# A fused pair of convolution layers on one Trainium2 core: two more chunks per image with a computed ninth tap, offsets of two chunks at once, and work moved between engines

## The chip, the core and the metric

The kernel runs on one core of one Trainium2 chip. The metric is the device time of one execution in microseconds (us). The kernel before takes 5768.44 us (median of 3 runs, 5765.39 to 5774.8).

The names of the engines in the profile: PE is TensorE's matmul, PEld its weight load, DVE is VectorE, ACT is ScalarE, POOL is GpSimd (here it does nothing but issue gathers), SP issues the plain DMAs.

## What is computed

Sixteen images of 64 channels and 64x64 pixels go through two residual layers, in float32.

```python
x = x + L0(_gn(x))      # _gn: group norm over pairs of channels
x = x + L1(_gn(x))

# L0: a depthwise 3x3 convolution whose kernels are computed from the image
xh = conv1x1(x, w_in, b_in)                          # 64 -> 128 channels
pooled = mean(xh, axis=(2, 3))
hcx = relu(pooled @ kg_w1.T + kg_b1)
kernels = (hcx @ kg_w2.T + kg_b2).reshape(b, c, 3, 3)
y = depthwise_conv3x3(xh, kernels)                   # padding 1
y = y * tanh(softplus(y))
L0 = conv1x1(y, w_out, b_out)                        # 128 -> 64 channels

# L1: a deformable 3x3 convolution
offset = conv3x3(x, w_off, b_off)                    # 18 channels
mask = sigmoid(conv3x3(x, w_mask, b_mask))           # 9 channels
# for each pixel and each of 9 taps: the four pixels around a displaced
# position are fetched, weighed bilinearly, summed and masked
val = (gather(iy0, ix0) * w00 + gather(iy0, ix0 + 1) * w01
       + gather(iy0 + 1, ix0) * w10 + gather(iy0 + 1, ix0 + 1) * w11) * mask
xd = einsum('bikhw,oik->bohw', val, w_def)           # 64 channels out
z = conv1x1(concat([xd, offset, mask]), w_1x1, b_1x1)
L1 = silu(batch_norm(z))
```

## The kernel before

An image has 8 chunks of 512 pixels. The program is written out by hand for every engine: a loop over images, in it the eight chunks, and in each chunk a list of steps. The engines meet through semaphores, each engine runs its own list strictly in order.

**Sampling (L1 of image b).** For a chunk and a tap k, POOL issues four indirect DMAs (`L493`), each of which fetches for 128 pixels the two pixels side by side in two rows, from a table in HBM to `gat[:, k]`. VectorE multiplies by the weights (`L1301`) and adds the four corners (`L1280`). Two taps make a pair: TensorE transposes the pair (`transposes`, `L663`, four 128x128 matmuls), ScalarE copies it out of PSUM (`L973`), TensorE multiplies it by the taps' output weights (`product`, `L672`) and adds it up in `z_ps`. The offsets and masks themselves enter by `L671`. ScalarE ends the chunk with a Silu (`L982`) and VectorE adds the residual (`finish`, `L1342`). POOL may run ahead of the others by about one chunk: before the taps 0, 2, 4, 6 and 7 of the next chunk it waits (`THROTTLE`) for the transposes of this one, because `gat` exists once.

**The computed ninth tap ("hat").** In the chunks named by `HATS` the ninth tap isn't gathered. Where a computed tap is used, a table of rows of the image (`hat_image`, loaded by SP) is multiplied by a matrix of hat functions. Per chunk: three selector matmuls of offsets and mask into `xh_ps` (`hat_y`, `hat_x`, `hat_mask`), with ScalarE and VectorE turning them into weights, all this during the chunk before; five instructions `hat_select` (`L1328`) on VectorE as the last of the chunk before; then four times (t = 0 to 3) `hat_up` (`L733`, five 128x512 matmuls into `yo_ps`), `hat_post` (`L1335`, VectorE multiplies `yo_ps` by the vertical weights) and `hat_out` (`L739`, or `L682` for the last, into `z_ps`). There is one bank for it, so `hat_up` t+1 waits for `hat_post` t. The eight instructions `hat_rows` on ScalarE make the vertical weights. Before, the chunks 0 to 4 of the images 1 to 15 have a hat, 75 chunks in all.

**Work for later images in the same lists.** While image b is sampled, chunks 0 to 4 also carry the depthwise convolution of image b+1 on VectorE (`convolve`, `L1168` and `L1171`, nine instructions over 1024 columns for two chunks at a time; then a clip to at most 20, `L1174`; `exp`, `ln`, `tanh` on ScalarE; `project` and `residual`), chunk 4 its second group norm (`group_mean`, `group_var`, `normalise`), and chunks 5 to 7 the preparation of its sampling: `to_table` (transposes of the normalised image, copied by ScalarE and stored in the table), `offsets` (six 128x512 matmuls with 41 output rows for a chunk, `L630`; then three ScalarE instructions, `L931`, `L932`, `L934`), `to_pixels` (`L638`, eight small matmuls that turn the offsets of two chunks to pixels on partitions, into `xh_ps`), and `points` (17 VectorE instructions that make indices and weights). `x_stats` to `kernels` and `hidden` (`L553`, eight matmuls) start image b+2.

**The order.** A plan is a tuple of (unit, step): the step is put behind the sampling of that many taps of the chunk. `plan_of` merges the plan of the chunk with `PLAN_HAT` (this chunk's hat) and `PLAN_NEXT_HAT` (the next chunk's). Within a unit the first two entries of `PLAN_HAT` come first, then the chunk's plan, then the rest of `PLAN_HAT`.

## Time and profile before

| | us |
|---|---|
| median of the runs | 5768.44 |
| the profiled execution | 5764.16 |
| its span, first to last instruction | 5762.4 |
| PE busy | 4653.8 (81%) |
| DVE busy | 4582.5 (80%) |
| POOL busy | 4105.2 (71%) |
| ACT busy | 2165.7 (38%) |
| mean granted TensorE clock | 0.833 of full speed |

The chain of work that ended last is put at 57% to PE, 28% to DVE and 6% to POOL. A chunk begins for VectorE with the copy `L1289`, which occurs once a chunk; the starts of these copies cut the trace into chunks and images. A float32 matmul over 512 columns is recorded as two instructions, so `hat_up` appears as 10 and `offsets` of one chunk as 12. POOL's busy time leaves out what lies between two gathers ("issue" in its idle time), so it is busier than its 71% says.

### The profile page before, as it was taken

The numbers are of one execution on the slowest core, as the hardware profiler recorded it, in microseconds if no ns is written. First come the engines' busy times: TensorE is split into PE (matmuls) and PEld (weight loads), VectorE is DVE, ScalarE is ACT, GpSimd is POOL, SyncE is SP. The second block draws the span as 40 slices with busy tenths as digits, with TensorE's granted clock in tenths as the row PEclk, the third lists the DMA queues.
The fourth block names the chain that finished last, engine by engine and source line by source line (L and its number), as shares of the span: only waits on it lengthen the run. The fifth ranks groups of instructions, "written<-read, shape, count | busy, mean of one in ns | idle before, by whom it ended". The sixth has DMA issues, their size and how long they took to land.

```text
span 5762.4 us, 38546 instructions
## 1 busy us (share of the span) xinstructions
PE 4653.8 (81%) x11780; PEld 1745.7 (30%) x11780; DVE 4582.5 (80%) x5064; ACT 2165.7 (38%) x3057; POOL 4105.2 (71%) x4315
## 2 busy tenths in 40 slices
PE   7576888978879788787887878788897887988783
PEld 3122332323323233232332323233232332323231
DVE  5978969789696886969879697886978979688664
ACT  3333434343343433434434344343433434343320
POOL 1777677776767767677776777767777677776776
PEclk8777888978789787888988889788887888978895
DMA  3334353343534435344343443434334353433433
GB/s 97 106 121 132 99 139 109 117 131 104 142 95 131 122 106 138 94 132 118 111 136 94 132 117 114 134 98 139 109 116 130 97 146 101 129 114 106 123 108 101
DMA packets 281823, 675.11 MB, mean 117 GB/s; under 512 B 77119, under 2 KB 116618, under 8 KB 279370
## 3 DMA queue, kind: packets, MB, share of 16 engines
q0 software_dynamic: 206784, 564.93, 33.2%
q1 hardware_dynamic: 74832, 107.71, 7.4%
q8 instruction: 93, 1.52, 0.1%
q14 instruction: 114, 0.93, 0.1%
HBM read 618.23 MB, written 54.12 MB: 117 GB/s over the span
## 4 chain that ended last, share of the span: by engine, by line
PE 57%; DVE 28%; POOL 6%; issue 5%; ACT 2%; DMA 1%; POOLq 0%; DVEq 0%; ACTq 0%; SPq 0%
PE yo_ps L733 15%; PE z_ps L672 8%; PE conv_ps L630 7%; DVE pairs L1280 6%; DVE conv_ps L1171 6%; POOL gat L493 6%; DVE gat L1301 6%; PE yo_ps L630 5%; PE tap_ps L663 4%; PE z_ps L739 4%; PE conv_ps L553 3%; PE z_ps L671 3%; PE xh_ps L638 2%; DVE stat L1197 1%; DVE xb L1195 1%
## 5 line engine op out<-in xcount | busy, mean ns | idle before, releaser
L493 POOL DMA_INDIRECT gat<-patch_table,ixu x4308 | 4097.2, 951 | 1643.5 <-issue 1268.0
L1301 DVE TENSOR_TENSOR gat<-gat,wgt_ps 128x1024 f32<-128x1024 f32 x1077 | 1305.1, 1214 | 553.4 <-DMA gat<-patch_table,ixu 546.6
L733 PE MATMUL yo_ps<-hat_s,hat_image 128*128 128x512 f32 x3000 | 1398.0, 614 | 8.7 <-DVE hat_wy L1335 8.7
L1280 DVE TENSOR_REDUCE pairs<-gat 128x256 f32<-128x1024 f32 x1024 | 1240.2, 1211 | 0.0
L663 PE MATMUL tap_ps<-ident,pairs 128*128 128x128 f32 x2048 | 398.2, 326 | 838.1 <-DVE pairs L1280 838.1
L973 ACT ACTIVATE val<-tap_ps 128x512 f32<-128x512 f32 x512 | 304.6, 595 | 1439.2 <-PE tap_ps L663 1438.2
L733 PEld LDWEIGHTS yo_ps<-hat_s,hat_image 128*128 128x128 f32 x3000 | 562.5, 196 | 821.2 <-issue 734.5
L672 PE MATMUL z_ps<-val,w_pair 128*64 128x512 f32 x1024 | 668.0, 752 | 13.6 <-ACT val L973 13.6
L663 PEld LDWEIGHTS tap_ps<-ident,pairs 128*128 128x128 f32 x2048 | 262.1, 162 | 1217.9 <-DVE pairs L1280 1033.8
L1171 DVE SCALAR_TENSOR_TENSOR conv_ps<-xh,kb,conv_ps 128x1024 f32<-128x1024 f32 x480 | 617.8, 1287 | 12.7
L1335 DVE TENSOR_TENSOR hat_wy<-yo_ps,hat_wy 128x512 f32<-128x512 f32 x300 | 206.6, 689 | 250.7 <-PE yo_ps L733 248.0
L630 PE MATMUL conv_ps<-np,w_om 128*41 128x512 f32 x732 | 400.2, 705 | 0.0
L630 PE MATMUL yo_ps<-np,w_om 128*41 128x512 f32 x804 | 361.4, 599 | 1.5 <-ACT cat L932 1.5
L739 PE MATMUL z_ps<-hat_wy,w_hat 128*64 128x512 f32 x450 | 290.0, 733 | 0.0
L553 PE MATMUL conv_ps<-n_z,w_in 64*128 64x512 f32 x224 | 204.4, 1078 | 87.3 <-DVE n_z L1091 87.3
L1328 DVE SCALAR_TENSOR_TENSOR hat_s<-hat_g,hat_c,xh_ps 128x512 f32<-128x512 f32 x375 | 252.7, 739 | 0.0
L994 ACT ACTIVATE hat_wy<-hat_wy,one_c 128x512 f32<-128x512 f32 x300 | 216.5, 722 | 9.7
L1010 ACT ACTIVATE hat_h<-xh_ps,hat_c 128x512 f32<-128x512 f32 x75 | 51.5, 686 | 427.3 <-PE xh_ps L714 427.3
L992 ACT ACTIVATE hat_wy<-hat_d,hat_c 128x512 f32<-128x512 f32 x300 | 211.9, 706 | 0.0
L672 PEld LDWEIGHTS z_ps<-val,w_pair 128*64 128x64 f32 x1024 | 119.1, 156 | 281.4 <-issue 220.1
L671 PE MATMUL z_ps<-cat,w_cat 41*64 41x512 f32 x256 | 199.0, 868 | 0.0
L714 PE MATMUL xh_ps<-cat,hat_sel 43*128 43x512 f32 x150 | 108.6, 812 | 97.3 <-DVE hat_d L1312 97.3
(219 smaller groups left out, 4304.9 us busy)
## 6 DMA issues: line engine op xcount, KB each, us to landing
gat<-patch_table,ixu POOLq DMA_INDIRECT x4308, 2.7
xb<-in_x SPq DMA_DIRECT2D x31, 1024.0 KB, 9.7
patch_table<-rec SPq DMA_DIRECT2D x120, 256.0 KB, 2.3
hat_image<-patch_table SPq DMA_DIRECT2D x135, 128.0 KB, 4.6
out<-n_z SPq DMA_DIRECT2D x128, 128.0 KB
patch_table<-np SPq DMA_DIRECT2D x2, 1072.5 KB
patch_table<-gat SPq DMA_DIRECT2D x8, 256.0 KB, 2.2
patch_table<-rec SPq DMA_DIRECT2D x16, 97.0 KB
```

The costliest lines, as they stand in the source:

```text
L493: pool.indirect_dma_start(gat[:, k, t * 2 * REC:(t + 1) * 2 * REC], None, table_rows, bass.IndirectOffsetOnAxis(ixu[:, i, k, t:t + 1], 0)) ...
L553: pe.matmul(hidden_ps(n, j)[:, :], w_in[C:, :], n0[C:, j, :], start=True, stop=True).then_inc(xh_mm, 1)
L630: m = pe.matmul((om_ps, yo_ps)[j][0:OM, :], w_om[:, i, :], inner(np1, 0, 128, c * ROWS + 2 * (i // 3), i % 3), start=(i == 0), stop=(i == 5))
L663: m = pe.transpose(tap_ps[p % 2][:, t * 128:(t + 1) * 128], pairs[:, p, t, :] if p < PAIRS else single[:, t, :], ident[:, :])
L671: pe.matmul(z_ps[0:C, :], w_cat[rows, :], cat[rows, span(q % NCH)], start=True, stop=False)
L672: pe.matmul(z_ps[0:C, :], w_pair[:, p, :], val[:, p % 2, :], start=False, stop=False)
L733: m = pe.matmul(hat_sum[:, :], hat_image[:, i, t, :], hat_s[:, i, :], start=(i == 0), stop=(i == HI - 1))
L739: pe.matmul(z_ps[0:C, :], w_hat[:, :], hat_wy[:, t, :], start=False, stop=False).then_inc(hat_used, 1)
L973: act.activation(val[:, p % 2, :], tap_ps[p % 2][:, :], ACT.Copy).then_inc(tap_done, 1)
L1171: dve.scalar_tensor_tensor(acc, src, kb[:, k:k + 1], acc, ALU.mult, ALU.add).then_inc(conv_sum, 1)
L1280: dve.tensor_reduce(total, gat[:, k, :].rearrange("p (t x c h) -> p t c x h", t=TILES, x=2, h=2), mybir.AxisListType.XY, ALU.add).then_inc ...
L1301: dve.tensor_tensor(patch, patch, wk.rearrange("p (n h) -> p n h", h=2).unsqueeze(2).to_broadcast([128, TILES * 2, C, 2]), ALU.mult).then_ ...
```

## The change

- Hats: `HATS` is (1, ..., 7) for the images 1 to 15 and `HATS0` (3, ..., 7) for image 0: 110 chunks in place of 75. Chunk 0 has none any more. `hat_image` is loaded once for every image, behind the store of chunk 6. `hat_post 0` and with it `hat_up 1` stand a unit (or, in chunks 1 to 3, the residual and a third of the convolution) later.
- Offsets of two chunks at once (images 1 to 15): `offsets_two` issues for each of the six weights one matmul for the even chunk to the partitions 0 to 40 of `om_ps` and one for the odd chunk to the partitions 64 to 104 of the same bank. Four calls an image. `to_pixels` writes to `yo_ps` (which `hat_up` uses too), and each waits for the other.
- VectorE gives to ScalarE: the clip (as a Relu of 20 - y, and `exp` takes it back), half of `normalise`, and the eight multiplications of `hidden`, all from image 1 or 2 on.
- VectorE's other work moves: `x_stats` from the chunks 0 to 3 to 5 and 6; `x_mean` to `kernels` from chunk 4 to chunk 7; `points` in two halves of 16 tiles each, in chunks 6 and 7, where one full-width set stood in chunk 7.

```diff
-HATS = (0, 1, 2, 3, 4)
+HATS0 = (3, 4, 5, 6, 7)
+HATS = (1, 2, 3, 4, 5, 6, 7)
...
 PLAN_PREPARE = (
-    ((1, "last_row"), (1, "to_table 0"), (2, "offsets 0"), (3, "to_table 1"), (3, "offsets 1"),
...
+    ((1, "last_row"), (1, "offsets 0"), (2, "to_table 0"), (2, "x_stats 0"), (3, "to_pixels 0"), (3, "to_table 1"), (4, "offsets 1"),
...
-PLAN_HAT = ((1, "hat_rows"), (1, "hat_up 0"), (2, "hat_post 0"), (3, "hat_up 1"), (5, "hat_post 1"), (5, "hat_out 0"), (5, "hat_up 2"),
+PLAN_HAT = ((1, "hat_rows"), (1, "hat_up 0"), (3, "hat_post 0"), (3, "hat_up 1"), (5, "hat_post 1"), (5, "hat_out 0"), (5, "hat_up 2"),
...
 def has_hat(q):
 
-    return NCH <= q < B * NCH and q % NCH in HATS
+    return q < B * NCH and q % NCH in (HATS if q >= NCH else HATS0)
...
@@ TensorE
+            def offsets_two(n, s):
+
+                if s == 0:
+                    pe.wait_ge(np_done, n * 2 + 2)
+                else:
+                    pe.wait_ge(om_done, n * NCH + s * 2)
+                for i in range(6):
+                    for j in range(2):
+                        m = pe.matmul(om_ps[C * j:C * j + OM, :], w_om[:, i, :], inner(np1, 0, 128, (s * 2 + j) * ROWS + 2 * (i // 3), i % 3),
+                                      start=(i == 0), stop=(i == 5))
+                m.then_inc(om_mm, 2)
...
             def to_pixels(n, s):
 
                 pe.wait_ge(om_done, n * NCH + s * 2 + 2)
+                if n > 0 and ups[0]:
+                    pe.wait_ge(hat_scaled, ups[0])
+                if n > 0:
+                    after_px.append(n * NCH + s * 2 + 3)
...
@@ TensorE, hat_up
+                if after_px:
+                    pe.wait_ge(px_done, after_px.pop())
+                ups[0] = HT * h + t + 1
...
@@ ScalarE, hidden
+                if n > 1:
+                    if s == 0:
+                        act.wait_ge(kernel_dve, n * KERNEL_STEPS + 7)
+                    for j in range(2):
+                        act.wait_ge(xh_mm, n * NCH + s * 2 + (j + 1))
+                        act.activation(n0[C:, j, :], xb[C:, n % 2, span(s * 2 + j)], ACT.Identity, bias=mr0[C:, 2:3],
+                                       scale=mr0[C:, 1:2]).then_inc(n0_done, 1)
...
@@ ScalarE, exp
+                    act.wait_ge(conv_sum, (n - 1) * CONV_SUMS + s * KK + KK)
+                    act.activation(u[:, :, :].rearrange("p j c -> p (j c)"), conv2_ps[:, :], ACT.Relu, bias=twenty, scale=-1.0).then_inc(clip, 2)
...
@@ ScalarE
+            def offsets_two(n, s):
+
+                for j in range(2):
+                    offsets(n, s * 2 + j, j)
...
@@ VectorE, convolve
-                if row == 2:
-                    dve.wait_ge(conv_sum, done + KK)
-                    dve.tensor_scalar(uc[:, :, :].rearrange("p j c -> p (j c)"), conv2_ps[:, :], 20.0, None, ALU.min).then_inc(clip, 2)
```

TensorE at the start of chunk 5 of an image (before): `L588` is `last_row`, `L600` `to_table`, `L630` the offsets of one chunk, `L638` `to_pixels`, the rest the taps.

```order
L588 MATMUL xh_ps<-ident,np 97x128 x2
L600 MATMUL conv_ps<-ident,np 128x128 x4
L630 MATMUL conv_ps<-np,w_om 41x512 x6
L663 MATMUL tap_ps<-ident,pairs 128x128 x4
L600 MATMUL conv_ps<-ident,np 128x128 x4
L630 MATMUL yo_ps<-np,w_om 41x512 x6
L600 MATMUL conv_ps<-ident,np 128x128 x4
L663 MATMUL tap_ps<-ident,pairs 128x128 x4
L671 MATMUL z_ps<-cat,w_cat 64x512
L672 MATMUL z_ps<-val,w_pair 64x512
L638 MATMUL xh_ps<-to_px,cat 128x27 x8
```

The same place now: `L765` is `hat_up`, `L602` `last_row`, `L645` the offsets of two chunks, `L612` `to_table`, `L690` the taps' transposes, `L660` `to_pixels`, `L741` `hat_x`.

```order
L765 MATMUL yo_ps<-hat_s,hat_image 128x512 x5
L602 MATMUL conv_ps<-ident,np 97x128 x2
L645 MATMUL conv_ps<-np,w_om 41x512 x12
L612 MATMUL conv_ps<-ident,np 128x128 x4
L690 MATMUL tap_ps<-ident,pairs 128x128 x4
L660 MATMUL yo_ps<-to_px,cat 128x27 x8
L612 MATMUL conv_ps<-ident,np 128x128 x4
L765 MATMUL yo_ps<-hat_s,hat_image 128x512 x5
L645 MATMUL conv_ps<-np,w_om 41x512 x12
L612 MATMUL conv_ps<-ident,np 128x128 x4
L741 MATMUL xh_ps<-cat,hat_sel 128x512
```

`to_pixels` now follows the offsets that it needs at a distance of eight transposes, and the second `hat_up` follows it at a distance of four.

VectorE in the middle of chunk 2 (before): `L1171` is the convolution, `L1174` the clip, `L1335` `hat_post` 1, `L1301` and `L1280` the taps, `L1101` `x_stats`.

```order
L1280 TENSOR_REDUCE pairs<-gat 128x4x64
L1171 SCALAR_TENSOR_TENSOR conv_ps<-xh,kb,conv_ps 128x1024 x3
L1174 TENSOR_SCALAR uc<-conv_ps 128x1024
L1335 TENSOR_TENSOR hat_wy<-yo_ps,hat_wy 128x512
L1301 TENSOR_TENSOR gat<-gat,wgt_ps 128x1024
L1280 TENSOR_REDUCE pairs<-gat 128x4x64
L1301 TENSOR_TENSOR gat<-gat,wgt_ps 128x1024
L1280 TENSOR_REDUCE pairs<-gat 128x4x64
L1101 BN_STATS stat<-xb 64x6 x2
L1335 TENSOR_TENSOR hat_wy<-yo_ps,hat_wy 128x512
```

The same place now (`L1228` convolution, `L1392` `hat_post`, `L1358` and `L1337` the taps).

```order
L1337 TENSOR_REDUCE pairs<-gat 128x4x64
L1228 SCALAR_TENSOR_TENSOR conv_ps<-xh,kb,conv_ps 128x1024 x3
L1392 TENSOR_TENSOR hat_wy<-yo_ps,hat_wy 128x512
L1358 TENSOR_TENSOR gat<-gat,wgt_ps 128x1024
L1337 TENSOR_REDUCE pairs<-gat 128x4x64
L1358 TENSOR_TENSOR gat<-gat,wgt_ps 128x1024
L1337 TENSOR_REDUCE pairs<-gat 128x4x64
L1392 TENSOR_TENSOR hat_wy<-yo_ps,hat_wy 128x512
```

The clip and `x_stats` are gone from between the convolution and `hat_post` 2.

VectorE at the start of chunk 7 now: `L1161` is `x_mean`, `L1294` to `L1300` the first part of `points` for the upper half, at 288 columns.

```order
L1346 COPY wgt_ps<-wgt 128x144
L1358 TENSOR_TENSOR gat<-gat,wgt_ps 128x1024
L1161 BN_AGGR aggr<-stat 64x2
L1294 TENSOR_TENSOR pt<-px,grid 128x288
L1295 TENSOR_SCALAR pt<-pt 128x288
L1297 CAST w<-pt 128x288
L1298 CAST fl<-w 128x288
L1299 TENSOR_TENSOR w<-fl,pt 128x288
L1300 TENSOR_TENSOR fl<-fl,w 128x288
L1358 TENSOR_TENSOR gat<-gat,wgt_ps 128x1024
L1337 TENSOR_REDUCE pairs<-gat 128x4x64
```

Two more parts of `points` (5 and 6 instructions), `x_var` and `x_norm` follow, each behind one more tap, before `hat_post` 0 of this chunk.

## Rows read from the trace of the kernel before

**Rows 1.** Busy time (and instructions) by engine, clock, DMA: chunks 0-7, image 6.

```profile
2614.03:2655.94 41.91, 33.54 (x78) 12.31 (x76) 39.25 (x42) 18.57 (x23) 31.86 (x34) 0.88 0.60 158
2655.94:2703.16 47.22, 37.12 (x85) 13.20 (x84) 43.76 (x47) 19.83 (x25) 35.58 (x39) 0.86 0.36 107
2703.16:2750.67 47.51, 36.86 (x85) 13.20 (x84) 43.77 (x47) 19.84 (x25) 30.38 (x33) 0.86 0.30 91
2750.67:2798.31 47.64, 36.84 (x85) 13.19 (x84) 43.76 (x47) 19.83 (x25) 30.28 (x33) 0.86 0.31 92
2798.31:2836.38 38.07, 34.44 (x99) 15.26 (x98) 32.44 (x43) 14.15 (x19) 28.94 (x31) 0.91 0.37 109
2836.38:2859.19 22.81, 22.81 (x82) 10.09 (x82) 21.31 (x21) 10.66 (x18) 17.19 (x19) 0.95 0.47 145
2859.19:2904.26 45.07, 43.14 (x126) 15.15 (x125) 22.01 (x21) 14.11 (x25) 34.04 (x36) 0.88 0.42 126
2904.26:2969.00 64.74, 51.19 (x115) 18.08 (x115) 41.59 (x55) 21.25 (x37) 49.40 (x51) 0.68 0.49 135
```

**Rows 2.** Groups by line, POOL: count, busy us, mean ns, idle before.

```profile
L493 POOL DMA_INDIRECT gat<-patch_table,ixu x4308 | 4097.2, 951 | 1643.5 <-issue 1268.0 <-PE tap_ps L663 264.9 <-DMA patch_table<-gat 110.5
```

**Rows 3.** Timeline, VectorE, chunk 2 of image 6: start, us, [idle before].

```profile
2709.12 0.69 DVE L1335 TENSOR_TENSOR hat_wy<-yo_ps,hat_wy 128x512 f32<-128x512 f32 x1 [1.00 <-PE yo_ps L733]
...
2726.40 1.21 DVE L1280 TENSOR_REDUCE pairs<-gat 128x256 f32<-128x1024 f32 x1
2727.53 3.93 DVE L1171 SCALAR_TENSOR_TENSOR conv_ps<-xh,kb,conv_ps 128x1024 f32<-128x1024 f32 x3
2731.57 1.23 DVE L1174 TENSOR_SCALAR uc<-conv_ps 128x1024 f32<-128x1024 f32 x1
...
2746.78 0.69 DVE L1335 TENSOR_TENSOR hat_wy<-yo_ps,hat_wy 128x512 f32<-128x512 f32 x1 [2.26 <-PE yo_ps L733]
2747.38 3.37 DVE L1328 SCALAR_TENSOR_TENSOR hat_s<-hat_g,hat_c,xh_ps 128x512 f32<-128x512 f32 x5
```

**Rows 4.** Timeline, TensorE, the same chunk.

```profile
2727.67 1.12 PE L663 MATMUL tap_ps<-ident,pairs 128*128 128x128 f32 x4 [7.08 <-DVE pairs L1280]
...
2734.04 4.56 PE L733 MATMUL yo_ps<-hat_s,hat_image 128*128 128x512 f32 x10
2738.53 1.07 PE L739 MATMUL z_ps<-hat_wy,w_hat 128*64 128x512 f32 x2
2739.53 1.12 PE L721 MATMUL xh_ps<-cat,hat_sel 43*128 43x512 f32 x2
2740.59 0.66 PE L663 MATMUL tap_ps<-ident,pairs 128*128 128x128 f32 x4
2741.18 1.07 PE L672 MATMUL z_ps<-val,w_pair 128*64 128x512 f32 x2
```

**Rows 5.** Timeline, TensorE, chunk 6 of image 6: offsets and to_pixels.

```profile
2867.90 5.31 PE L630 MATMUL yo_ps<-np,w_om 128*41 128x512 f32 x12
...
2878.55 1.96 PE L638 MATMUL xh_ps<-to_px,cat 41*128 41x27 f32 x16
2880.44 7.04 PE L630 MATMUL conv_ps<-np,w_om 128*41 128x512 f32 x12
```

**Rows 6.** Timeline, ScalarE, chunk 6: two of the three instructions behind the offsets.

```profile
2866.51 0.68 ACT L931 ACTIVATE cat<-conv_ps,vec 32x512 f32<-32x512 f32 x1 [6.96 <-PE conv_ps L630]
...
2867.91 0.71 ACT L934 ACTIVATE cat<-cat,half_c 9x512 f32<-9x512 f32 x1
```

**Rows 7.** Groups by line, VectorE: the longest of the 17 instructions of points.

```profile
L1249 DVE TENSOR_TENSOR pt<-pt,fl 128x576 f32<-128x576 f32 x15 | 11.6, 772 | 0.5
```

**Rows 8.** Busy time: images 1-13; chunks 3-7 of image 0; image 14.

```profile
494.79:5081.88 4587.09, 3813.75 (x9699) 1427.54 (x9698) 3741.14 (x4070) 1796.72 (x2523) 3322.53 (x3493) 0.84 0.41 119
281.74:494.79 213.05, 149.71 (x416) 58.27 (x416) 156.39 (x172) 70.96 (x110) 161.26 (x171) 0.75 0.42 124
5081.88:5423.68 341.80, 277.04 (x705) 101.56 (x704) 276.50 (x292) 132.03 (x184) 244.72 (x259) 0.86 0.40 115
```

138 lines of the change are left out of this document (79 added, 59 removed).

## The prediction

> **What bounds the kernel now.** I read three views in this order: busy time per chunk, GpSimd's line, and the timelines of VectorE and TensorE in one chunk. The thirteen middle images take 4587.09 us, 352.9 each [rows 8]. By chunk [rows 1]: 41.9 for chunk 0, 47.5 for each of 1 to 3, 38.1, then 22.8, 45.1 and 64.7 (132.6 for 5 to 7). Two different limits are to be seen.
>
> First, the gathers. One takes 0.95 us and some 0.30 us of issue (1268.0 over 4308), so 1.25 us [rows 2]: 36 are 45 us, 32 are 40. GpSimd waits for TensorE only 265 us in all [rows 2]. In chunk 6 TensorE and VectorE have 43 and 22 us of work, GpSimd 34.0 and 36 pauses of 0.30, which fills the 45 [rows 1]. An image has 268 gathers, 335 us of its 352.9.
>
> Second, in chunks 1 to 3 VectorE is busy for 43.8 of 47.5 us [rows 1] and waits 1.00 us for `hat_up` 0 and 2.26 us for `hat_up` 3 [rows 3]. TensorE stood 7.08 us before 2727.67 for the fourth tap; behind that its four transposes take 1.12 us, later 0.66 [rows 4]: the clock had fallen to half and came back within the next 5 us or so. There the loop is VectorE, then TensorE, then five `hat_select`.
>
> **What goes.** 35 more hats save 140 gathers, 140 x 1.25 = 175 us of GpSimd's time; per image 8, so 325 us. It is a gain only where the gathers set the time.
>
> **What a hat costs TensorE.** Prices at full clock from start to start [rows 4]: `hat_up` 4.49, `hat_out` 1.00, selector 1.06, four transposes 0.59, product 1.0. A hat is 4 x 4.49 + 4 x 1.0 + 3 x 1.06 = 25.1 us; the taps with their sum are 4 x 0.59 + 5 x 1.0 = 7.4. So 32.5 us for a chunk with a hat and one after it, before anything else.
>
> **Offsets of two chunks.** One chunk's take 5.3 us [rows 5]. No trace here shows two matmuls in two column halves, so a pair costs between 5.3 (side by side) and 10.6 (one behind the other), if the array loses nothing by the switch. I take 5.3: they share no output partitions and the width is that of the row. The upper end is a rival.
>
> [...]
>
> **Chunks 5 and 6.** TensorE has, at full clock: chunk 5, 32.5 + five `to_table` (3.0) + `last_row` 0.3 + two `to_pixels` at 1.9 (3.8, [rows 5]) + two pairs (10.6) = 50.2. Chunk 6 the same with three `to_table` and no last row: 48.7. Then the waits. Behind each pair ScalarE has six instructions of about 0.7 us [rows 6], 4.2 us. Behind the first pair of a chunk TensorE has only eight transposes (1.2) before `to_pixels` wants them: 3.0 us idle. The copy of the pixels (about 0.5) stands before the next `hat_up`: once in chunk 5 (a `to_table` hides the other), twice in 6. So 53.7 and 52.7. In chunks 5 and 6 the gathers need only 40, so nothing but TensorE is late.
>
> [...] If `to_pixels` had its cover, the 6 us of waiting an image would go.
>
> **Chunk 7.** TensorE: 32.5 - 3.2 (chunk 0 has no hat) + `hidden` 8 x 0.89 (12 records in 5.3 us, two per matmul, [rows 5]) 7.1 + the small matmuls about 2.9 = 39.3. But `hat_up` 1 waits for `hat_post` 0, which on VectorE stands behind three multiplications and two sums at 1.13 [rows 3], the copy, half of `points` and seven small instructions. `points` is 17 instructions of at most 0.77 us at full width [rows 7]; at half width between 6.6 and 13.1, I take 7.4. With 5.6 + 0.3 + 7.4 + 1.5 = 14.8, less about 1.5 by which VectorE enters the chunk ahead, TensorE waits from about 5.9 to 13.3: 7.4 us. As before 2727.67 [rows 4] the clock is low behind such a pause: 2.0 us over the `hat_up`. The Silu, `finish` and the copy end the chunk: 1.6. Sum 50.3. Before, the chunk took 64.7, so `hidden` on ScalarE and `points` ahead of time do help.
>
> **Clock in 5 and 6.** In the trace the offsets behind `to_pixels` took 7.04 and not 5.31 us [rows 5]. Four such places, with pauses in front now; I charge two, 3.4 us (none 0, all 6.8). Chunks 5 to 7: 53.7 + 52.7 + 50.3 + 3.4 = 160.1, against 132.6.
>
> **Chunk 0.** VectorE's work: nine taps, each a multiplication and a sum at 1.13 from start to start [rows 3], 20.3; convolution 3 x 3.93, 11.8; `hat_select` 3.4; copy and two for the hat about 1.5: 37.0. The lead of one chunk that GpSimd has after TensorE's long chunks covers its 45. Gain 4.9.
>
> **Chunks 1 to 3.** `hat_post` 0 later removes the wait of 1.00 [rows 3]. The end of the chunk hangs on `hat_up` 2 to `hat_select`. `hat_up` 2 started 30.9 us into the chunk, behind low-clock work [rows 4]. Now the fourth tap is summed at 23.3 (24.4 before, less the 1.00), the third part of the convolution ends at 27.2, and `hat_post` 1 at 27.9, without the clip of 1.23; TensorE is ready at that time. So `hat_up` 2 starts at 28.0, ends at 32.5; `hat_out`, selector, transposes, product end at 36.1; `hat_up` 3 at 40.6, `hat_post` 3 at 41.3, selection 3.3: 44.6. The two waits of before and the clip alone are 4.5 us, `x_stats` comes on top, and 2.9 come back: what is late next is again `hat_up` 3, now for nearly 3 us, because TensorE's 12.6 us from `hat_up` 2 on don't shrink. The new pause of TensorE before `hat_up` 1 (about 6.6 us, low clock after) ends before 23.3 and costs nothing. The Relu of ScalarE lies beside this; were it uncovered, 1.1 a pair of chunks. Gain 3 x 2.9 = 8.7.
>
> **Chunk 4.** It loses VectorE's part of `normalise` and the steps from `x_mean` to `kernels`, and gains the selection for chunk 5. The same chain without the convolution: copy, `project`, five operations of taps and about 2.8 of residual bring `hat_post` 0 to 10.5, `hat_up` 1 ends at 15.0, TensorE's transposes, two sums and `hat_out` 0 run from 16.1 to 19.7, `hat_up` 2 to 24.2, `hat_out` to product 3.7, `hat_up` 3 to 32.4. TensorE then has 5.7 more before the next `hat_up` 0 (output, transposes, two products, last output, selector): 38.1 against 38.1.
>
> **Sum.** An image: 37.0 + 3 x 44.6 + 38.1 + 160.1 = 369.0, against 352.9: +16.1, times 13 is +209. Image 0, chunks 3 to 7, which had no hat at all: 44.6 + 38.1 + 160.1 = 242.8 against 213.05 [rows 8]: +30. Image 14 prepares no `hidden`; its 10 us go, 359 against 341.80 [rows 8]: +17. Image 15 has nothing but sampling, so the gathers set it, 8 fewer: -10. Together +246. The profiled execution took 5764.16 us (its span 5762.4), which gives 6010 by the sum; the median of the runs lies 4 above it, 6014. I say 6010.
>
> **Rivals.**
> - Column halves don't run side by side: four pairs an image at 5.3 more, 21 us, times 15, +318: 6330. For it: no pair of matmuls in the trace overlaps by more than its end. Against: nothing in the program couples the halves. Chance 0.10.
> - The gathers set the time after all (faster). TensorE's list is filled without the pauses in chunks 5 to 7 and the clock stays at its upper level: 50.2 + 48.7 + 39.3 = 138.2, so 347 an image, -6 in each of 14, and with image 0 and the -10 of image 15 about 5680; the whole 175 us would be 5593, the floor. For it: TensorE already ran 22.81 of 22.81 us and 43.14 of 45.07 in chunks 5 and 6 at 0.95 and 0.88 [rows 1]. Against: the three waits follow from the order, and 70 us of hat are added to just these chunks, of which the pairs give back 21. The point from which it decides: chunks 5 to 7 below 352.9 - 37.0 - 133.8 - 38.1 = 144.0 us. Chance 0.20.
> - Both about cancel, half of my waits being real: within 0.2% of before, 5768. Chance 0.05.
> - My forecast, 0.65; its own range: a pair a quarter dearer is 1.3 us times 60, +80; the clock's charge -50 to +50; the waits behind the pairs, 12 ScalarE instructions that may overlap, -60; `points` at its upper bound +80. So 5900 to 6150.
>
> **How the numbers follow.** 0.2% is 11.5 us, about what a measurement can tell. Slower 0.65 + 0.10 = 0.75, same 0.05, faster 0.20. The range reaches from the side of the fast rival to above the forecast's own upper end: 5710 to 6200; left out are about 0.12 below and 0.08 above.
>
> **What would show it.** Right: in the chunks by time an image of 365 to 373 us; chunks 5 and 6 at 52 to 57 each with TensorE busy for over 45; chunk 7 near 50 with a pause of 6 to 8 us before `hat_up` 1; chunks 1 to 3 at 44 to 45 and a wait for `hat_up` 3 of 3 us on VectorE; GpSimd's wait for TensorE up from 265 us to 700 or more; the twelve-matmul call at about 5.3 us. Wrong: chunks 5 to 7 below 145, GpSimd's waits near 265; or 10.6 us for the call; or a chunk 0 of 45, which would mean that the lead doesn't cover the gathers.

## The result, and the profile after

The changed kernel takes 6131.43 us in the median of 4 runs (6128.56 to 6132.0), the kernel before 5768.55 in 4 runs beside it: ratio 1.0627 [1.0608, 1.0645], so 6.3% slower. Forecast were 6010 and a range of 5710 to 6200. The profiled execution has a span of 6130.2 us. Its page begins:

```profile
span 6130.2 us, 43351 instructions
PE 5130.1 (84%) x13530; PEld 2001.7 (33%) x13530; DVE 4574.5 (75%) x5463; ACT 2667.2 (44%) x3622; POOL 3961.8 (65%) x4175
```

VectorE has 8 us less than before and GpSimd 143 less, TensorE 476 more. Images are counted from 0 here, as in [rows 8]; by this count the image of [rows 1] and [rows 3] to [rows 6], called 6 there, is number 7. By time, in the order of [rows 1]: the eight chunks of image 8, then, as in [rows 8], images 1 to 13, chunks 3 to 7 of image 0, image 14, and last image 15. Columns: window, length, busy us of PE, PEld, DVE, ACT, POOL, granted clock, DMA share, GB/s.

```profile
3177.55:3214.20 36.65, 21.69 (x38) 6.83 (x38) 36.41 (x36) 16.52 (x22) 27.37 (x29) 0.53 0.69 174
3214.20:3259.95 45.75, 38.41 (x87) 13.92 (x86) 41.30 (x45) 22.25 (x28) 33.51 (x36) 0.89 0.34 104
3259.95:3305.08 45.13, 37.17 (x85) 13.57 (x84) 41.21 (x44) 20.93 (x26) 30.26 (x33) 0.89 0.32 96
3305.08:3351.86 46.78, 38.45 (x85) 13.84 (x84) 41.20 (x45) 20.93 (x26) 30.19 (x33) 0.85 0.30 92
3351.86:3390.36 38.50, 35.95 (x89) 13.79 (x88) 30.90 (x43) 21.54 (x23) 29.19 (x31) 0.96 0.37 110
3390.36:3444.63 54.27, 50.42 (x182) 22.41 (x182) 28.87 (x34) 23.67 (x38) 33.50 (x36) 0.97 0.37 113
3444.63:3502.50 57.87, 53.42 (x174) 21.85 (x172) 35.00 (x52) 22.13 (x35) 30.98 (x33) 0.91 0.30 91
3502.50:3556.44 53.94, 43.78 (x113) 18.35 (x112) 30.52 (x49) 21.94 (x33) 31.62 (x35) 0.84 0.37 100
528.76:5450.83 4922.07, 4136.60 (x10998) 1616.65 (x10998) 3710.25 (x4369) 2207.12 (x2978) 3205.59 (x3381) 0.87 0.37 108
279.65:528.76 249.11, 220.51 (x642) 89.57 (x640) 166.56 (x216) 111.53 (x157) 157.54 (x167) 0.92 0.35 103
5450.83:5816.67 365.84, 308.36 (x810) 118.61 (x810) 278.28 (x322) 157.87 (x214) 242.93 (x256) 0.87 0.36 106
5816.67:6130.20 313.53, 264.62 (x588) 93.20 (x588) 208.10 (x224) 83.06 (x132) 225.31 (x238) 0.88 0.36 106
```

The 13 images take 378.6 us each, before 352.9. Against the image of [rows 1], chunk 0 is 5.3 us shorter and chunks 1 to 3 together 4.7; chunk 4 is nearly as before (38.5 for 38.1); chunks 5 to 7 take 166.1 where they took 132.6, and the whole loss lies there. In the mean of the 13 images they take 166.3 and took 130.1. In chunks 5 and 6 TensorE is busy for 50.4 of 54.3 and 53.4 of 57.9 us, while VectorE has 29 and 35 us of work. Against before: images 1 to 13 +335 (forecast +209), image 0 +36 (+30), image 14 +24 (+17), image 15 with 313.5 us 25 shorter (-10); the sum is +370, the spans differ by 368.

GpSimd's line, which answers to [rows 2] (count, busy us, mean ns, idle us before and what ended it):

```profile
L505 POOL DMA_INDIRECT gat<-patch_table,ixu x4168 | 3953.8, 949 | 2151.8 <-issue 1174.1 <-PE tap_ps L690 868.4 <-DMA patch_table<-gat 109.0
```

The 140 gathers are gone, and GpSimd's wait for TensorE has grown from 265 to 868 us. What was saved has become waiting. Now TensorE in chunks 5 to 7 of image 8, which answers to [rows 5] (start, us, [idle before]):

```profile
3396.42 5.35 PE L645 MATMUL conv_ps<-np,w_om 128*41 128x512 f32 x24
...
3406.15 2.22 PE L660 MATMUL yo_ps<-to_px,cat 41*128 41x27 f32 x16 [3.26 <-ACT cat L988]
3409.22 5.40 PE L765 MATMUL yo_ps<-hat_s,hat_image 128*128 128x512 f32 x10
...
3460.68 2.15 PE L660 MATMUL yo_ps<-to_px,cat 41*128 41x27 f32 x16 [3.26 <-ACT cat L988]
3463.42 7.37 PE L765 MATMUL yo_ps<-hat_s,hat_image 128*128 128x512 f32 x10 [0.59 <-ACT px L993]
...
3492.34 6.23 PE L765 MATMUL yo_ps<-hat_s,hat_image 128*128 128x512 f32 x10 [0.59 <-ACT px L993]
...
3514.43 1.12 PE L690 MATMUL tap_ps<-ident,pairs 128*128 128x128 f32 x4 [3.84 <-DVE pairs L1337]
3518.04 7.38 PE L765 MATMUL yo_ps<-hat_s,hat_image 128*128 128x512 f32 x10 [1.98 <-DVE hat_wy L1392]
3531.49 5.79 PE L765 MATMUL yo_ps<-hat_s,hat_image 128*128 128x512 f32 x10
```

Two chunks' offsets take 5.35 us for 24 records, what one chunk's 12 took before. ScalarE's six instructions leave TensorE idle for 3.26 us, and the pixels for 0.59: both waits were forecast (3.0 and 0.5). What was not forecast in its size is the `hat_up` behind them. At a granted clock of 1.00 it takes 4.5 us [rows 4]; here 5.40, 7.37, 6.23, 7.38 and 5.79: 9.7 us an image too much. It is the granted clock. Read in steps of 0.5 us, it is 0.50 from 3408.0 to 3411.0, from 3462.5 to 3469.0, from 3493.5 to 3496.0, from 3510.5 to 3523.5 and from 3531.0 to 3534.0, and 1.00 within 0.5 us before and behind each of these stretches. The first two stretches begin in the `to_pixels` behind the pauses of 3.26 us, the third 0.7 us into the `hat_up` behind the pause of 0.59, the fourth at the end of a pause of 2.37 us, the fifth in the `hat_out` behind 18 records of 128x1 (`L548`, 2.17 us); each ends inside a `hat_up`. In the first 3.96 us of the one at 3518.04 the clock is 0.50, in the 3.4 us behind them 0.74 in the mean. The pause before that `hat_up` is in three parts, 2.37, 3.84 and 1.98 us, with a few small instructions between them.

Chunk 3, the last of the chunks with the convolution, TensorE and then VectorE, which answers to [rows 4] and [rows 3]:

```profile
3319.53 5.95 PE L765 MATMUL yo_ps<-hat_s,hat_image 128*128 128x512 f32 x10 [6.38 <-DVE hat_wy L1392]
3325.41 1.12 PE L741 MATMUL xh_ps<-cat,hat_sel 43*128 43x512 f32 x2
3328.48 0.65 PE L690 MATMUL tap_ps<-ident,pairs 128*128 128x128 f32 x4 [1.95 <-DVE pairs L1337]
3329.07 1.87 PE L698 MATMUL z_ps<-cat,w_cat 41*64 41x512 f32 x2
3330.87 1.97 PE L699 MATMUL z_ps<-val,w_pair 128*64 128x512 f32 x2
3332.63 1.92 PE L771 MATMUL z_ps<-hat_wy,w_hat 128*64 128x512 f32 x2
3334.48 5.31 PE L765 MATMUL yo_ps<-hat_s,hat_image 128*128 128x512 f32 x10
```

```profile
3328.35 3.93 DVE L1228 SCALAR_TENSOR_TENSOR conv_ps<-xh,kb,conv_ps 128x1024 f32<-128x1024 f32 x3
3332.18 0.68 DVE L1392 TENSOR_TENSOR hat_wy<-yo_ps,hat_wy 128x512 f32<-128x512 f32 x1
3339.83 0.69 DVE L1392 TENSOR_TENSOR hat_wy<-yo_ps,hat_wy 128x512 f32<-128x512 f32 x1 [2.45 <-PE yo_ps L765]
3347.96 0.69 DVE L1392 TENSOR_TENSOR hat_wy<-yo_ps,hat_wy 128x512 f32<-128x512 f32 x1 [2.81 <-PE yo_ps L765]
```

VectorE waits 2.81 us for `hat_up` 3, as forecast ("nearly 3"). But there is a second wait of 2.45 us for `hat_up` 2, which starts 29.4 us into the chunk and not 28.0: three pairs of products of 1.9 us, which take 1.07 at a clock of 1.00 [rows 4], stand before it, and it takes 5.31 itself. The clock is up in the second half of `hat_up` 1 (1.00 from 3322.5 to 3325.4), TensorE then waits 1.95 us, and from 3328.5 to 3334.5 the clock is 0.56. In chunks 1 and 2, of 45.75 and 45.13 us, `hat_up` 2 starts at 28.6 and 28.5.

### The profile page after: what moved, and what is told of

Read it like the earlier page. It is cut to its first block, busy times and chain, and to the rows that moved or that the text cites. A ratio compares the mean times of both kernels' runs of the same rounds, so it can differ in the third digit from the quotient of the medians.

```text
span 6130.2 us, 43351 instructions
## 1 busy us (share of the span) xinstructions
PE 5130.1 (84%) x13530; PEld 2001.7 (33%) x13530; DVE 4574.5 (75%) x5463; ACT 2667.2 (44%) x3622; POOL 3961.8 (65%) x4175
## 4 chain that ended last, share of the span: by engine, by line
PE 58%; DVE 31%; issue 5%; ACT 3%; POOL 2%; DMA 0%; DVEq 0%; ACTq 0%; SPq 0%
PE yo_ps L765 26%; DVE gat L1358 7%; DVE conv_ps L1228 6%; DVE pairs L1337 6%; PE z_ps L699 6%; PE conv_ps L645 5%; PE z_ps L771 5%; DVE hat_s L1385 3%; PE tap_ps L690 3%; PE yo_ps L660 2%; POOL gat L505 2%; PE z_ps L698 2%; PE xh_ps L748 2%; DVE xb L1249 1%; PE conv_ps L569 1%
## 5 line engine op out<-in xcount | busy, mean ns | idle before, releaser
L505 POOL DMA_INDIRECT gat<-patch_table,ixu x4168 | 3953.8, 949 | 2151.8 <-issue 1174.1
L765 PE MATMUL yo_ps<-hat_s,hat_image 128*128 128x512 f32 x4400 | 2270.7, 668 | 370.4 <-DVE hat_wy L1392 343.5
L765 PEld LDWEIGHTS yo_ps<-hat_s,hat_image 128*128 128x128 f32 x4400 | 903.7, 215 | 1675.6 <-issue 1271.3
L1358 DVE TENSOR_TENSOR gat<-gat,wgt_ps 128x1024 f32<-128x1024 f32 x1042 | 1259.5, 1213 | 76.6 <-DMA gat<-patch_table,ixu 68.4
L1337 DVE TENSOR_REDUCE pairs<-gat 128x256 f32<-128x1024 f32 x1024 | 1239.2, 1210 | 0.0
L1392 DVE TENSOR_TENSOR hat_wy<-yo_ps,hat_wy 128x512 f32<-128x512 f32 x440 | 302.7, 688 | 1193.3 <-PE yo_ps L765 1191.9
L690 PE MATMUL tap_ps<-ident,pairs 128*128 128x128 f32 x2048 | 369.6, 308 | 381.2 <-DVE pairs L1337 381.2
L1228 DVE SCALAR_TENSOR_TENSOR conv_ps<-xh,kb,conv_ps 128x1024 f32<-128x1024 f32 x480 | 617.5, 1287 | 12.7
L690 PEld LDWEIGHTS tap_ps<-ident,pairs 128*128 128x128 f32 x2048 | 247.7, 154 | 775.3 <-DVE pairs L1337 554.4
L771 PE MATMUL z_ps<-hat_wy,w_hat 128*64 128x512 f32 x660 | 393.5, 681 | 0.0
L1385 DVE SCALAR_TENSOR_TENSOR hat_s<-hat_g,hat_c,xh_ps 128x512 f32<-128x512 f32 x550 | 370.8, 740 | 0.0
L1050 ACT ACTIVATE hat_wy<-hat_wy,one_c 128x512 f32<-128x512 f32 x440 | 317.6, 722 | 14.3
L645 PE MATMUL conv_ps<-np,w_om 128*41 128x512 f32 x1440 | 321.1, 595 | 0.0
L1048 ACT ACTIVATE hat_wy<-hat_d,hat_c 128x512 f32<-128x512 f32 x440 | 310.7, 706 | 0.0
L985 ACT ACTIVATE cat<-conv_ps,vec 32x512 f32<-32x512 f32 x121 | 82.1, 679 | 430.2 <-PE conv_ps L645 426.2
L660 PE MATMUL yo_ps<-to_px,cat 41*128 41x27 f32 x960 | 125.4, 278 | 97.7 <-ACT cat L988 97.7
L741 PE MATMUL xh_ps<-cat,hat_sel 43*128 43x512 f32 x220 | 138.6, 713 | 52.5 <-DVE hat_d L1369 52.5
## 6 DMA issues: line engine op xcount, KB each, us to landing
xb<-in_x SPq DMA_DIRECT2D x31, 1024.0 KB, 10.6
```

What stands on the lines that cost most here:

```text
L505: pool.indirect_dma_start(gat[:, k, t * 2 * REC:(t + 1) * 2 * REC], None, table_rows, bass.IndirectOffsetOnAxis(ixu[:, i, k, t:t + 1], 0)) ...
L645: m = pe.matmul(om_ps[C * j:C * j + OM, :], w_om[:, i, :], inner(np1, 0, 128, (s * 2 + j) * ROWS + 2 * (i // 3), i % 3), start=(i == 0), s ...
L690: m = pe.transpose(tap_ps[p % 2][:, t * 128:(t + 1) * 128], pairs[:, p, t, :] if p < PAIRS else single[:, t, :], ident[:, :])
L765: m = pe.matmul(hat_sum[:, :], hat_image[:, i, t, :], hat_s[:, i, :], start=(i == 0), stop=(i == HI - 1))
L771: pe.matmul(z_ps[0:C, :], w_hat[:, :], hat_wy[:, t, :], start=False, stop=False).then_inc(hat_used, 1)
L1048: act.activation(hat_wy[:, t, :], hat_d[:, :], ACT.Abs, bias=hat_c[:, HI + t:HI + t + 1]).then_inc(hat_lines, 1)
```

## The experiments

Twelve kernels ran in three groups, four together on one chip beside the kernel before (whose median there was 5757.52, 5765.86 and 5768.99 us, in the order of the groups). A ratio is to that kernel; an interval stands in brackets. "After" is the changed kernel; since it wasn't in these groups, a difference to it is given by the medians and, where that differs, by the ratios times 5768. Where the text gives a mean of a chunk, it is over the images 1 to 13 of the profiled execution.

**e1, the halves one behind the other.**

```
-                for i in range(6):
-                    for j in range(2):
+                for j in range(2):
+                    for i in range(6):
```

> The changed kernel, with the twelve offset matmuls of a call issued as six for the even chunk and then six for the odd one, so that neighbours use the same half of the columns. Theory A (the halves run side by side and TensorE sets the end of chunks 5 and 6): a call takes 10.6 us and not 5.35, four calls an image, 21 us more in each of 15 images: 6131 + 315 = 6450 us, within 40. Theory B (the offsets' time on TensorE is covered by the waits for ScalarE and VectorE): the call gets longer but the time stays within 60 us of 6131. Theory C (the halves do not run side by side, the short call has another cause): the call stays at 5.35 us and the time at 6131.

6331.81 us, ratio 1.1000 [1.0981, 1.1018]: 200 us more than after (215 by the ratios). TensorE in chunk 6:

```profile
3507.04 8.82 PE L645 MATMUL conv_ps<-np,w_om 128*41 128x512 f32 x24
```

So two chunks' matmuls do run at the same time in the order of the change: the same 24 records take 8.82 us and not 5.35 when one half's six stand behind the other's, both at a granted clock of 1.00. 15 images by 4 pairs by 3.47 are 208 us, which is what was measured; TensorE has no cover there. So theory A has the mechanism, and its 6450 us were too many because the call got 3.47 us longer and not 5.25; theories B and C fall. The rival of the prediction that the halves don't run side by side falls too. That it is 8.82 and not 10.6 shows some overlap even so; why isn't settled.

One chunk's 12 records take 5.31 us [rows 5], twice that is 10.6. Here two halves in turn give 10.6 / 5.35 = 1.98 times, nearly the full factor of 2. Both halves use the same rows, and the call is 0.04 us longer than that of one chunk.

**e2, the change with the hats where they were.** Everything else of the change stays.

```
-HATS0 = (3, 4, 5, 6, 7)
-HATS = (1, 2, 3, 4, 5, 6, 7)
+HATS0 = ()
+HATS = (0, 1, 2, 3, 4)
```

> The changed kernel with the computed ninth tap in chunks 0 to 4 of the images 1 to 15, as before the change, and in none of image 0; all else stays changed. Theory A (the added time is TensorE's work for the hats in chunks 5 to 7): chunks 5 to 7 fall from 166 us to what the gathers allow, about 130, an image takes at most 352 us, the time is 5680 to 5770 us, that is the rest of the change costs nothing. Theory B (the work given to ScalarE, the moved statistics and the sharing of one bank by to_pixels and hat_up cost the time): it stays above 5900 us.

5631.95 us, ratio 0.9784 [0.9768, 0.98]: 2.2% faster than before, and some 8% faster than after. Chunks 5 to 7 of image 7, and GpSimd's line:

```profile
2753.06:2781.09 28.03, 24.68 (x101) 9.72 (x100) 24.16 (x26) 12.39 (x20) 21.21 (x23) 0.88 0.41 129
2781.09:2826.57 45.48, 37.06 (x156) 18.61 (x156) 30.63 (x42) 18.78 (x33) 34.38 (x36) 0.81 0.46 145
2826.57:2884.70 58.13, 41.00 (x83) 16.29 (x82) 34.88 (x55) 21.52 (x34) 44.37 (x46) 0.59 0.51 127
```

```profile
L505 POOL DMA_INDIRECT gat<-patch_table,ixu x4308 | 4096.3, 951 | 1495.2 <-issue 1277.8 <-PE tap_ps L690 108.8 <-DMA patch_table<-gat 108.6
```

Chunks 5 to 7 are back at 131.6 us (theory A said about 130), the time is 48 us below A's range, and GpSimd's wait for TensorE is 109 us, less than before. An image takes 342.1 us with 268 gathers, 335 us of them: this kernel is nearly bound by the gathers. So the whole loss is the added hats, in chunks 5 to 7 as the prediction had it; the rest of the change is a gain. How it becomes a gain is to be seen in GpSimd's wait for TensorE in the kernels with the same 4308 gathers (e7, e8 and e11 come further down); the order of the spans is that of the waits:

| | GpSimd's wait for TensorE, us | span, us |
|---|---|---|
| before | 264.9 | 5762.4 |
| e8 | 226.1 | 5726.7 |
| e11 | 183.3 | 5694.2 |
| e7 | 152.4 | 5669.0 |
| e2 | 108.8 | 5613.5 |

The waits differ by 156 us from first to last, the spans by 149. What is saved on the other engines shows in the time as a shorter wait of GpSimd, in whichever chunk that falls.

**e3, to_pixels a unit later**, behind one more set of transposes:

```
-(3, "to_pixels 0"), (3, "to_table 1"), (4, "offsets 1")
+(3, "to_table 1"), (4, "to_pixels 0"), (4, "offsets 1")
-(3, "to_pixels 2")
+(4, "to_pixels 2")
```

> The changed kernel with to_pixels 0 and 2 one unit later, behind hat_up 1, on every engine, so that TensorE has other work while ScalarE finishes the offsets. Theory A (the pauses of 3.26 us before to_pixels and the low clock behind them are on the path): both pauses go, chunk 5 falls by about 3.5 us and chunk 6 by 5 to 6, 9 an image, 6131 - 130 = 6000 us, within 30. Theory B (something else ends there, the pause only moves to the next wait): within 20 us of 6131.

6086.09 us, ratio 1.0568 [1.055, 1.0585]: 45 us less than after (34 by the ratios), a third of what was expected or less. TensorE in chunk 5 of image 8:

```profile
3385.83 1.12 PE L612 MATMUL conv_ps<-ident,np 128*128 128x128 f32 x4 [3.90 <-ACT rec L964]
...
3393.29 1.93 PE L660 MATMUL yo_ps<-to_px,cat 41*128 41x27 f32 x16 [0.88 <-DVE hat_wy L1392]
3395.15 7.05 PE L645 MATMUL conv_ps<-np,w_om 128*41 128x512 f32 x24
```

The 3.26 us before `to_pixels` are gone, but ScalarE, busy with the six instructions, now brings the copy of the first transposes late, and `to_table` 1 waits 3.90 us; and the low clock hits the offsets, 7.05 us and not 5.35, with the clock at 0.50 from 3396.0 to 3399.0. Chunk 5 got 3.3 us longer, chunk 6 4.1 shorter. Here a pause that comes from ScalarE's queue moved when TensorE's order was changed; it didn't go.

Of the 3.1 us that an image gains in the mean, 1.9 lie in chunk 3, which the edit doesn't touch. It takes 44.47 us and not 46.78. TensorE there, in image 7, where the chunk begins at 2911.12:

```profile
2925.57 7.63 PE L765 MATMUL yo_ps<-hat_s,hat_image 128*128 128x512 f32 x10 [6.39 <-DVE hat_wy L1392]
...
2934.53 0.66 PE L690 MATMUL tap_ps<-ident,pairs 128*128 128x128 f32 x4 [0.27 <-DVE pairs L1337]
...
2938.97 4.56 PE L765 MATMUL yo_ps<-hat_s,hat_image 128*128 128x512 f32 x10 [0.92 <-DVE hat_wy L1392]
```

Here the clock is 0.50 for most of `hat_up` 1, to 2931.5 (it takes 7.63 us, in after 5.95), the pause behind it is 0.27 and not 1.95 us, the clock is 1.00 for the products, and `hat_up` 2 starts 27.9 us into the chunk. That is the prediction's chain (28.0 and 44.6) as it stands. Here a slow `hat_up` 1 costs nothing, and in after a slow stretch behind it does. Why the clock comes back late in one run and early in the other isn't shown.

**e4, hat_post 0 early again**, as before the change:

```
-PLAN_HAT = (... (3, "hat_post 0"), ...
+PLAN_HAT = (... (2, "hat_post 0"), ...
```

> The changed kernel with hat_post 0 back at unit 2 (hat_up 1 stays at unit 3), so that it is no longer behind the second part of points in chunk 7 or behind the residual and a third of the convolution in chunks 1 to 3. Theory A (the later hat_post 0 saved 1 us a chunk in chunks 1 to 3 and costs about 4 in chunk 7 with the low clock behind it): chunk 7 falls by 4 to 6 us, chunks 1 to 3 rise by up to 1 each, net 1 to 3 an image faster, 6090 to 6120 us. Theory B (it has to be late for VectorE's sake): slower than 6131 by over 15 us.

6334.88 us, ratio 1.1003 [1.0985, 1.1022]: 203 us more than after (217 by the ratios). Theory A falls: chunk 7 gives only 1.2 us, and the other chunks lose far more. Theory B's "over 15 us" holds, though it named no such size. On TensorE's list `hat_up` 1 stands at unit 3 before the change, in it and here; only `hat_post` 0 moves, and `hat_up` 1 waits for it. Chunks 1 to 3 take 49.4, 48.1 and 47.9 us, chunk 4 42.5 and chunk 5 57.4. TensorE in chunk 2 of image 8, which begins at 3368.53:

```profile
3377.97 4.46 PE L765 MATMUL yo_ps<-hat_s,hat_image 128*128 128x512 f32 x10
...
3393.03 1.11 PE L690 MATMUL tap_ps<-ident,pairs 128*128 128x128 f32 x4 [7.24 <-DVE pairs L1337]
...
3399.57 4.97 PE L765 MATMUL yo_ps<-hat_s,hat_image 128*128 128x512 f32 x10
```

`hat_up` 2 starts 31.0 us into the chunk, where it stood before the change (30.9), although VectorE has the clip and `x_stats` no longer. With the early `hat_post` 0, `hat_up` 1 is done early and one pause of 7.24 us stands before the fourth tap; the four transposes and three products behind it run at a clock of 0.50 and set the start. The late `hat_post` 0 puts `hat_up` 1 in the middle, and the pauses are 6.38 and 1.95; inside that `hat_up` the clock comes back (1.00 from 3322.5, above). The prediction gave this move 1.00 us a chunk; here it is worth 7.8 in chunks 1 to 3 together, 4.0 in chunk 4 and 3.1 in chunk 5, and costs 1.2 in chunk 7.

**e5, hats in chunks 0 to 5, and e6, in 0 to 4 and 7.**

```
e5: HATS0 = (3, 4); HATS = (0, 1, 2, 3, 4, 5)
e6: HATS0 = (3, 4); HATS = (0, 1, 2, 3, 4, 7)
```

> The changed kernel with hats in chunks 0 to 5 (3 and 4 of image 0). The version with 0 to 4 took 5632 us, 342 an image; its gathers alone need 336 (268 at 1.25 us). Theory A (a chunk that prepares the next image has no room on TensorE for a hat): chunk 5 goes from 28 to about 54 us, chunks 6 and 7 give back 10 to 15 of it because the gathers are ahead, an image takes 350 to 360 us, the time 5740 to 5900. Theory B (the gathers set the time as long as TensorE's sum of work is below them): 4 gathers fewer, 337 an image, 5560 us.

> The changed kernel with hats in chunks 0 to 4 and 7 (3 and 4 of image 0). Chunk 7 took 55 to 58 us with TensorE busy for 41 of them at a granted clock of 0.59, so at full clock it has room for a hat of 25 us. Theory A (room on TensorE within the chunk decides): chunk 7 stays at 54 to 58, the four gathers are saved, 337 to 342 an image, 5560 to 5640 us. Theory B (any hat behind chunk 4 costs its work): chunk 7 or the chunks behind it grow by over 10, over 5770 us.

e5: 5699.6 us, ratio 0.9882 [0.9865, 0.9898]. e6: 5612.62 us, ratio 0.9736 [0.9716, 0.9756]. First chunks 5 and 6 of e5, image 7:

```profile
2806.22:2856.85 50.63, 46.80 (x166) 22.22 (x166) 24.30 (x28) 19.71 (x33) 31.67 (x33) 0.90 0.37 111
2856.85:2887.92 31.07, 25.93 (x106) 10.65 (x104) 30.32 (x42) 13.90 (x23) 23.54 (x25) 0.89 0.41 127
```

then chunk 7 of e6, image 7, with GpSimd's line:

```profile
2848.62:2902.70 54.08, 44.39 (x118) 18.48 (x118) 35.31 (x57) 24.44 (x37) 40.93 (x44) 0.91 0.43 121
```

```profile
L505 POOL DMA_INDIRECT gat<-patch_table,ixu x4240 | 4033.7, 951 | 1552.0 <-issue 1252.2 <-PE tap_ps L690 190.3 <-DMA patch_table<-gat 109.5
```

A hat in chunk 5 costs that chunk 22.6 us against e2, and chunk 6 gives 14.4 back: GpSimd issues 33 and 25 gathers in the two, in e2 23 and 36, so it has caught up in the long chunk. In the mean an image takes 349.4 us, 7.3 more than in e2. That is theory A's mechanism in smaller size: its 350 to 360 us and 5740 to 5900 are both missed from below. Part of the reason is image 0, whose chunks 3 to 7 take 206.8 us and in e2, without a hat there, 218.5.

A hat in chunk 7 costs nothing that can be told: in this image 54.1 us with it and 58.1 without, while chunk 6 takes 49.0 for 45.5. It brings nothing that can be told either: the images 1 to 13 take 343.1 us each, in e2 342.1, although four gathers an image are gone. The time lies in theory A's range all the same. What e6 gains over e2 in the profiled executions comes from the chunks 3 to 7 of image 0 (11.4 us) and from the images 14 and 15 (4.5 and 6.1). The place decides what a hat costs: nothing in chunk 7, where TensorE's work of 44.4 us fits into the 54.1, and much in chunk 5, where TensorE already prepares the next image.

**e7, e2 with the halves serial, and e8, e2 with hat_post 0 early** (edits as in e1 and e4).

> The version with hats in chunks 0 to 4, with the offsets of a call issued as six matmuls for the even chunk and then six for the odd one. Serial calls took 8.82 us and not 5.35 in the changed kernel, 14 us an image. Theory A (in chunks 5 to 7 without hats the gathers end last): the 14 us are covered, 5632 us within 25. Theory B (TensorE sets the end there too): 5632 + 210 = 5840 us.

> The version with hats in chunks 0 to 4, with hat_post 0 back at unit 2. In the changed kernel this undoing made chunks 1 to 3 longer by 3.0 us on average and chunk 4 by 4. Theory A (the later hat_post 0, which splits TensorE's pause of 7 us, is what quickens chunks 0 to 4; the clip and the statistics taken from VectorE bring nothing by themselves): the gain over the kernel before goes, 5740 to 5830 us. Theory B (it is VectorE's lighter load): 5632 us within 30.

e7: 5658.29 us, ratio 0.9805 [0.9773, 0.9836], where e2 had 0.9784 [0.9768, 0.98]. The same edit that costs 200 us in after costs 26 here by the medians and 12 by the ratios, and the intervals overlap. Theory A holds: its 25 us are missed by one by the medians and kept by the ratios. All four calls lie in chunks 5 and 6, and these take 28.0 and 45.7 us in the mean, in e2 27.9 and 45.9: TensorE's longer work in the preparation is covered there. Only chunk 7 is longer (60.5 for 56.2). e8: 5739.05 us, ratio 0.9953 [0.9937, 0.9969], 107 us behind e2. So of e2's gain of 2.2% over before, 1.7 hang on the late `hat_post` 0, as theory A has it (its lower end was 5740 us).

**e9, after with the pauses filled.** Matmuls whose output nobody reads stand where TensorE would wait: 3 before `to_pixels` 0 and 2, and 2, 4 and 2 behind `x_mean`, `x_var` and `x_norm`. The wait of `to_pixels` for the offsets now stands behind the fill.

```
+            def fill(bank, times):
+                for _ in range(times):
+                    pe.matmul(bank[:, :], ident[:, :], kg_w2[:, 0:4, :]..., start=True, stop=True)
...
+                if n > 0 and s % 2 == 0:
+                    fill(yo_ps, 3)
```

> The changed kernel with matmuls of constants (128x512, nobody reads their result) in TensorE's pauses: three before to_pixels 0 and 2 in chunks 5 and 6 (pauses of 3.26 us), and two, four and two behind x_mean, x_var and x_norm in chunk 7. They fit the pauses, so only the clock is changed. Theory A (the low clock behind the pauses is what made chunks 6 and 7 longer than forecast): hat_up 1 of chunk 6 falls from 7.4 to 4.5 us, those of chunk 7 from 7.4 and 5.8 to 4.5, 8 us an image, 6131 - 115 = 6016 us, within 40. Theory B (the clock is not on the path there): 6131 or, if the fillers delay something, up to 60 more.

6027.47 us, ratio 1.0446 [1.0429, 1.0464]: 104 us less than after with more work, within what was expected. Chunks 6 and 7 of image 7, then TensorE: `hat_up` 1 of chunk 6 in image 6, the same in image 7, and `hat_up` 1 of chunk 7 in image 7:

```profile
3017.91:3075.76 57.85, 56.00 (x180) 22.84 (x178) 35.01 (x52) 22.08 (x35) 30.95 (x33) 0.91 0.30 91
3075.76:3126.84 51.08, 47.54 (x129) 19.33 (x128) 30.51 (x50) 21.90 (x33) 31.65 (x35) 0.97 0.39 107
```

```profile
2667.52 5.95 PE L778 MATMUL yo_ps<-hat_s,hat_image 128*128 128x512 f32 x10 [0.59 <-ACT px L1006]
...
3036.63 7.42 PE L778 MATMUL yo_ps<-hat_s,hat_image 128*128 128x512 f32 x10 [0.59 <-ACT px L1006]
...
3091.29 4.56 PE L778 MATMUL yo_ps<-hat_s,hat_image 128*128 128x512 f32 x10 [0.73 <-DVE hat_wy L1405]
```

The `hat_up` in chunk 7 that took 7.38 us takes 4.56 at a clock of 1.00, and the chunk 51.1 and not 53.9; chunk 1 takes 46.4, chunks 2 and 3 44.5, and chunk 4 36.8. In chunk 6 of image 7 the fill did nothing: the `hat_up` still takes 7.42, with the clock at 0.50 from 3036.0 to 3042.0. In image 6 the same matmuls behind the same fill take 5.95, with 0.50 from 2667.0 to 2670.0, and the third `hat_up` 4.53 and not 6.23. Over the images 1 to 13, seven have a chunk 6 of 54.6 to 54.8 us and six one of 57.8 to 58.0; in after all thirteen have the latter. In the mean an image is 7.3 us shorter than in after: 2.3 in chunk 7, 1.7 in chunk 6, 2.1 in chunks 1 to 3 and 1.2 in chunk 4. So the gain is of the size that I named, and nearly half of it lies in chunks where nothing was filled.

**e10, e6 with the fill of chunk 7.**

```
e6, and behind x_mean, x_var, x_norm: fill(om_ps, 2), fill(om_ps, 4), fill(om_ps, 2)
```

> The version with hats in chunks 0 to 4 and 7 (5613 us) with the same fillers in chunk 7 alone. Theory A (TensorE's clock sets chunk 7's length of 54 us there too): 4 to 6 us less in chunk 7, 5613 - 70 = 5540 us at best, or about 5590 where the gathers (264 at 1.25 us, 331 an image) then end last. Theory B (the gathers already end last): 5613 within 15.

5603.17 us, ratio 0.9708 [0.9692, 0.9724], the lowest of all and 2.9% faster than before; its interval overlaps with that of e6, so the fill's worth here isn't shown. That is theory B: chunk 7 takes 54.0 us in the mean, in e6 55.4.

**e11, the kernel before with hat_post 0 late, and e12, e6 with the clip on VectorE.**

```
e11 (before):  -(2, "hat_post 0")   +(3, "hat_post 0")
e12 (e6):      -act.activation(u[...], conv2_ps[...], ACT.Relu, bias=twenty, scale=-1.0)
               -act.activation(u[...], u[...], ACT.Exp, bias=twenty, scale=-1.0)
               +act.activation(u[...], u[...], ACT.Exp)
               +dve.tensor_scalar(uc[...], conv2_ps[...], 20.0, None, ALU.min)
```

> The kernel before with one edit, hat_post 0 and hat_up 1 at unit 3 as in the change. Theory A (the split of TensorE's pause of 7 us in chunks 0 to 3 is worth 2 to 3 us a chunk by itself, as its undoing cost): 5766 - 100 = 5670 us, within 30. Theory B (it needs VectorE's lighter load, the clip and statistics still in the way): within 25 us of 5766.

> The version with hats in chunks 0 to 4 and 7 (5613 us) with the clip as an instruction of VectorE again, and Exp without the Relu before it. By the prediction's own chain the clip stands before hat_post 1 and so before hat_up 2: theory A, 1.1 us a chunk in four chunks of 15 images, +65 us, 5680. Theory B (TensorE's chain at low clock ends there, not VectorE): 5613 within 20.

e11: 5701.73 us, ratio 0.989 [0.9869, 0.9911]. That one edit in the table makes the kernel before 67 us faster, where theory A had 96 within 30, so at the edge of its range, and clear of theory B. But the gain isn't where the theory put it: chunks 1 to 3 are 1.2 us shorter together, chunk 0 is 1.9 longer, chunk 4 1.3 shorter, and chunks 5 to 7, which the edit doesn't touch, 4.8 shorter (chunk 7 alone 6.1). GpSimd's wait for TensorE falls from 264.9 to 183.3 us. e12: 5700.0 us, ratio 0.9871 [0.9853, 0.9889], 87 us behind e6 (78 by the ratios), as theory A has it. VectorE and TensorE of e12 in chunk 1 of image 7, which begins at 2619.26:

```profile
2646.56 1.22 DVE L1225 TENSOR_SCALAR uc<-conv_ps 128x1024 f32<-128x1024 f32 x1
```

```profile
2648.43 4.56 PE L765 MATMUL yo_ps<-hat_s,hat_image 128*128 128x512 f32 x10 [0.68 <-DVE hat_wy L1389]
```

With the late `hat_post` 0 TensorE waits for the `hat_post` that stands behind the clip, so the clip is on the path; with the early one it isn't, which is why the lighter VectorE brought e4 nothing. The chunks 1 to 3 together, in the mean, show it:

| us | clip and `x_stats` on VectorE there | without them |
|---|---|---|
| `hat_post` 0 early | 142.4 (before) | 143.6 (e8) |
| `hat_post` 0 late | 141.2 (e11) | 136.1 (e2) |

The late `hat_post` alone brings 1.2 us, the lighter VectorE alone nothing, both 6.3; with the clip alone put back (e12) it is 140.3. The two edits are worth something together: neither the count of VectorE's work nor that of its waits shows that. e2 and e8 hold the other parts of the change too, which this table doesn't separate.

## Why the prediction was right, and where it was short

- **What binds.** Right. The prediction said that the saved gathers are no gain unless chunks 5 to 7 stay below 144.0 us. They take 166.1, in the mean 166.3; GpSimd's wait for TensorE went from 265 to 868 us ("700 or more"). e2 shows the other side of the same condition: without the added hats 131.6 us, and a faster kernel. The fast rival (0.20) had TensorE busy for 138.2 us without a pause; it was busy for 147.6 and idle for 18.5. It fell on the waits and on the clock, and not on the pairs.
- **Column halves.** Right: 5.35 for 5.3 us. The range also held a pair a quarter dearer, +80 us: no run shows such a price, the calls took 5.35 us. e1 removes the serial rival; it was 8.82, not 10.6, so by the prediction's own sum its time would have been 6010 + 208 = 6218, not 6330.
- **The waits in chunks 5 and 6.** Right in size: 3.26 for 3.0, 0.59 for 0.5. e3 shows that ScalarE's queue makes the longer one.
- **Chunks 0 and 4.** 36.65 for 37.0 and 38.50 for 38.1.
- **Chunks 5 to 7 and the clock.** The mis-sized term. Chunk by chunk they take 54.3, 57.9 and 53.9 us; forecast were 53.7, 52.7 and 50.3, and 3.4 for the clock in the first two. I charged 3.4 us in all for the clock in chunks 5 and 6 and 2.0 in chunk 7. The five slow `hat_up` alone cost 0.9 + 2.9 + 1.7 + 2.9 + 1.3 = 9.7 us, 4.3 more than was charged; the chunks take 6.0 more than the 160.1. I had taken the charge from the offsets behind `to_pixels`, 7.04 us in place of 5.31 [rows 5]. Behind a pause of 3.26 us and `to_pixels` the `hat_up` paid up to 2.9, with the clock at 0.50 from 3462.5 to 3469.0. In chunk 7 the pause before `hat_up` 1 was right in size, 8.2 us in three parts for 7.4, but `hat_up` 1 starts at 15.5 and not at 13.3.
- **Chunks 1 to 3.** 137.7 for 133.8. The step that failed is "the new pause of TensorE before `hat_up` 1 ... ends before 23.3 and costs nothing". The pause ends in time, and a slow `hat_up` 1 costs nothing by itself; but a second pause of up to 1.95 us follows it, and the products before `hat_up` 2 run at the lower clock (0.56 in the mean from 3328.5 to 3334.5), 1.9 us each, as does part of `hat_up` 2 (5.31 us). Where they didn't (chunk 3 of e3) the chunk took 44.47 us, the forecast 44.6. Together with the sums above, 3.9 + 6.0 - 0.35 + 0.4 = 9.9 us for image 8 (378.9, 369.0 forecast); in the mean of the 13 images it is 9.6, 126 us in all, and with the images 0, 14 and 15 (+6, +7, -15) about the 121 by which the time was missed. e9, which only fills pauses, brings 104 us back: most of the shortfall is the clock. That all of it is, isn't shown, since chunk 6 answered to the fill in seven of the 13 images only.
- **The late hat_post 0.** I counted the wait of 1.00 us that it removes. e4, e8 and e11 measure 203, 107 and 67 us, by what stands around it. It splits TensorE's one pause of about 7 us in two, and makes the clip worth taking away (e12). The fourth tap's transposes do start about 1 us earlier, as I counted (23.4 for 24.5); the rest lies in the clock behind them: from their start to `hat_up` 2 it was 6.37 us [rows 4], with the clock at 0.50 up to 2733.5, and is 4.59, 5.09 and 6.00 in chunks 1 to 3. That chunks 1 to 3 came out within 3.9 us is in part luck: I counted the clip and the wait as two separate gains, and e8 and e11 show that each alone brings little or nothing.
- **Image 15.** -25 for -10. Its chunk 0 takes 25.5 us and not 40.6: VectorE is busy for 25.2 of them, and the gathers have been made ahead, since GpSimd has had time to spare in the image before (it waited 50.6 us for TensorE there) and works on only 21 in this chunk. The other seven chunks are 10.2 us shorter, which are the eight gathers that I had counted.
- **The signs.** Named right: GpSimd's wait, TensorE busy for over 45 us in chunks 5 and 6, chunk 5, the wait of 3 us for `hat_up` 3, the call of 5.3 us. Missed, all on the side of too short: an image of 365 to 373 us (378.6), chunk 6 at 52 to 57 (57.9), chunk 7 near 50 (53.9), chunks 1 to 3 at 44 to 45 (45.8, 45.1, 46.8).

## What to carry to other kernels

Before work is moved from one engine to another, work out stage by stage which engine is last there: the same hat costs nothing in chunk 7, where the gathers are late, and over 20 us in chunk 5, where TensorE prepares (7 us of an image once the gathers have caught up). And a chunk that lets the gathers run ahead pays in a later chunk, so the sum over an image decides. On TensorE, count a pause before large matmuls twice, once as idle time and once for the clock behind it: in chunk 6 it was 3.26 us idle and then 2.9 us more in the `hat_up`, most of which ran at 0.50. And when a move pays more than the wait that it removes, look at whether it split a long pause, as here one of 7.24 us (e4) into 6.38 and 1.95 (after).

## What the runs showed of the hardware that was not expected

- Matmuls of 41 output columns in the two column halves, issued in turn, overlap almost fully: 24 records in 5.35 us where 12 took 5.31. Six then six take 8.82.
- With filling matmuls, 8 in three places, the granted clock was 1.00 all through one `hat_up` (7.38 to 4.56 us in chunk 7). Another, in chunk 6 behind 3 matmuls (2.74 us), had a shorter stretch at 0.50 in some images (7.37 to 5.95 us) and not in others (7.42), with the same instructions. The runs don't tell what makes the difference.
- The same pause, 6.39 and 6.38 us before `hat_up` 1, went with two lengths of chunk 3: 44.47 us where the clock was back at 1.00 only from 2932.0 (`hat_up` 1 of 7.63 us, e3), 46.78 where it was back early (from 3322.5, `hat_up` 1 of 5.95 us, after).
- In chunk 0 the mean granted clock is 0.53 and nothing is lost by it, since VectorE is busy for 36.4 of its 36.7 us. A kernel's mean clock says as little: it rose from 0.833 to 0.865 from before to after and was 0.819 in e2, the faster one.
